# Reordered halves, turns and routing, and low parts of the last down weights on GpSimd, in a two-layer Perceiver kernel

## The diff under test

In the first attention GpSimd and ScalarE make the low and high parts of the next key and value weights inside the last probability tiles and no longer behind them; TensorE takes part of a key chunk before it turns the maxima, the rest before it spreads them, and turns keys between products of the fourth key chunk instead of the values' products. In the second block some turns stand later or earlier between other products, and batch 0's router runs inside batch 1's products. In the first expert block the products of batch 1 for the second step come before the first step's turns. In the last block the low parts of the down weights are made by GpSimd instead of VectorE.

```diff
             def half(n, weights=lambda: None, splits=lambda: None):    # GpSimd
...
-                sum_probs(n + 1, range(NT // 2, NT))
+                sum_probs(n + 1, range(NT // 2, 11))
+                weights()
+                sum_probs(n + 1, range(11, NT))
                 splits()
-            half(-1, lambda: (weights_low(0), context_low(0, 0)))
-            half(0, lambda: (context_low(0, 1), context_low(0, 2)))
-            half(1, lambda: (context_low(0, 3), weights_low(1)))
+            half(-1, lambda: weights_low(0), lambda: context_low(0, 0))
+            half(0, splits=lambda: (context_low(0, 1), context_low(0, 2)))
+            half(1, lambda: weights_low(1), lambda: context_low(0, 3))
...
+            def down_low(step, par, src, n):
+
+                pool.wait_ge(dnH_ready, step + 1)
+                nc.gpsimd.tensor_tensor(dnL[par][:, 0:n], src, dnH[par][:, 0:n].bitcast(F32),
+                                        ALU.subtract).then_inc(dnL_ready, 1)
+
+            def down_block(step, c):
+                lo, hi = BLOCKS[c]
+                down_low(step, (c + 1) % 2, dn1[:, lo:hi], hi - lo)
+
...
             rsqrt(rstd[:, 0:B], var[:, 0:B], B).then_inc(rstd_ready, 1)
+            down_low(0, 0, dnsh[:], SHW // P)
             for c in range(1, NCH):
                 gate_up_low(c + 1, (c + 1) % 2, gu1[c], 2 * CW)
+                down_block(c, c - 1)
             with pool.Fori(1, E1 // IT) as i:
                 for c in range(NCH):
                     gate_up_low(NCH * i + c + 1, (c + 1) % 2, gu1[c], 2 * CW)
+                    down_block(NCH * i + c, (c + NCH - 1) % NCH)
+            down_block(E1 // CH, NCH - 1)
...
                     key_squares(n + 2, 3)      # ScalarE, half
+                    weights()
                     exps(n + 1, range(13, NT))
...
-            half(-1, lambda: (weights_high(0), context_high(0, 0)))
+            half(-1, lambda: weights_high(0), lambda: context_high(0, 0))
...
-            swiglu(1, range(FB))
+            swiglu(1, range(0, 6))
+            router_tanh(0)
+            swiglu(1, range(6, FB))
...
-            swiglu(1, range(0, 2))      # VectorE
             add_batch(3, 0, CO[0])
             normal_stats(0)
-            swiglu(1, range(2, 4))
+            swiglu(1, range(0, 2))
             normal_tokens(0)
-            swiglu(1, range(4, 5))
+            swiglu(1, range(2, 3))
             copy_batch(6, 0)
             split_batch(0)
-            swiglu(1, range(5, FB))
+            swiglu(1, range(3, 6))
+            route(0)
+            swiglu(1, range(6, FB))
...
-            route(0)
             products0(0, 0, range(1))
+            route(1)
             products0(1, 1, range(1))
-            route(1)
             products0(0, 0, range(1, B))
...
-            down_low(0, 0, dnsh[:], SHW // P)      # VectorE, last block
-            split_down(1, 0)
...
-                if dn_next is not None:      # VectorE, step6
-                    split_down(step + 2, dn_next)
...
                 key_chunk(n + 2, 0)      # TensorE, after_scores
+                key_chunk(n + 2, 1, [0])
                 transpose_maxima(n + 1)
-                key_chunk(n + 2, 1, [0])
                 if n >= 0:
                     spread_reciprocals(n)
+                key_chunk(n + 2, 1, [1])
                 spread_maxima(n + 1)
-                key_chunk(n + 2, 1, [1])
                 key_chunk(n + 2, 2, turns=range(0, GH))
-                key_chunk(n + 2, 3, turns=() if fills else range(GH, 2 * GH))
-                for i, f in enumerate(fills):
-                    value_fill(f, n + 2, range(GH, 2 * GH) if i == 0 else ())
+                key_chunk(n + 2, 3, turns=range(GH, 2 * GH))
+                for f in fills:
+                    value_fill(f)
...
-            for j in range(0, 7):
+            for j in range(0, 9):
                 value_tile(n, j)
             turn_batch(hx, 2, 0)
...
+            swiglu(0, 7)
             turn_batch(yt, 5, 1)
-            swiglu(0, 7)
...
+                if f == 2:
+                    turn_batch(xn, 6, 0)
                 if f == 4:
-                    turn_batch(xn, 6, 0)
-                if f == 6:
                     pe.wait_ge(xT_ready, 6)
...
                 last.then_inc(t0_done, 1)      # TensorE, step0
-                if more:
-                    gate_up0(e + 1, 1 - par, batches)
+                if more and ahead:
+                    gate_up0(e + 1, 1 - par)
...
             gate_up0(0, 0, range(1, B))
-            step0(0, 0, first=True, batches=range(1, B))
+            gate_up0(1, 1, range(1, B))
+            step0(0, 0, first=True, ahead=False)
```

## The computation

```python
x = x + L0_xattn(norm(x), ctx)      # 16 heads, 4 kv heads of 128, context 2048: rms norm of q and k, softmax
x = x + L0_attn(norm(x), ...)       # cumulative gates, then u * silu(g) @ w_out.T
x = x + L0_ffn(norm(x), ...)        # shared expert + the best of 8 experts (router: argmax, sigmoid of the max)
x = x + L1_xattn(norm(x), ctx, ...) # decayed scan of the context, layer norm
x = x + L1_attn(norm(x), ...)       # rotary, causal window, 16 heads
x = x + L1_ffn(norm(x), ...)        # shared expert + 6 of 32 experts, width 176:
#   logits = xf @ w_router ; combine = weights of the chosen experts
#   routed = sum over e of combine[:, e] * (silu(xf @ gate_w[e]) * (xf @ up_w[e])) @ down_w[e]
```

## The kernel as it stood

| what | value |
|---|---|
| time, median of 3 runs | 702.52 us (700.83 to 706.88) |
| profiled execution: its own time, its span | 696.32 us, 694.5 us |
| TensorE busy (PE) | 639.1 us, 92% |
| VectorE (DVE) | 496.5 us, 71% |
| GpSimd (POOL) | 358.7 us, 52% |
| ScalarE (ACT) | 325.1 us, 47% |
| chain that ended last, by engine | PE 65%, DVE 13%, POOL 9%, ACT 6%, issue 6% |

### Profiler output for the unedited kernel

The page is one execution under the profiler, slowest core; times in us unless marked ns, Lnnn a source line. Parts: engine busy times, 40 slices in busy tenths (PEclk is TensorE's granted clock), DMA queues, the critical chain, the costliest instruction groups (busy, mean ns, idle before and its releaser), DMA issues.

```text
span 694.5 us, 9539 instructions
## 1 busy us (share of the span) xinstructions
PE 639.1 (92%) x3212; PEld 482.4 (69%) x3212; DVE 496.5 (71%) x876; ACT 325.1 (47%) x743; POOL 358.7 (52%) x251
## 2 busy tenths in 40 slices
PE   7898998999989999999998999798889988999997
PEld 5566556667666676766765678687646668989997
DVE  4577887788867878878789645665666746675664
ACT  2555833918338182553804433464026634555552
POOL 3648797797767777576766203351100303545350
PEclk9999999999999999999999999999999999999999
DMA  9700000001000023003300070600700102544400
GB/s 316 259 1 1 0 1 0 1 0 31 1 0 1 2 105 138 1 0 122 132 6 0 1 288 10 293 0 4 314 1 1 42 1 63 182 147 166 151 0 16
DMA packets 12521, 48.62 MB, mean 70 GB/s; under 512 B 1856, under 2 KB 2240, under 8 KB 11200
## 3 DMA queue, kind: packets, MB, share of 16 engines
q1 hardware_dynamic: 11776, 46.79, 18.1%
q10 hardware_dynamic: 704, 1.32, 0.6%
HBM read 47.84 MB, written 0.26 MB: 69 GB/s over the span
## 4 chain that ended last, share of the span: by engine, by line
PE 65%; DVE 13%; POOL 9%; ACT 6%; issue 6%; DMA 1%; DVEq 0%; SPq 0%; POOLq 0%; ACTq 0%
PE ps L1634 11%; POOL psums L482 6%; PE ps L1907 6%; PE ps L1909 5%; PE ps L1908 5%; PE ps L1900 3%; PE ps L1622 3%; PE ps L1623 3%; PE ps L1621 3%; PE ps L1675 2%; PE ps L1808 2%; PE ps L1604 2%; PE ps L1542 2%; PE ps L1545 1%; PE ps L2013 1%
## 5 line engine op out<-in xcount | busy, mean ns | idle before, releaser
L482 POOL TENSOR_TENSOR psums<-psums,S 128x512 f32<-128x512 f32 x108 | 140.7, 1303 | 14.3
L1634 PE MATMUL ps<-S,V 128*128 128x512 f32 x256 | 128.8, 592 | 0.0
L1011 DVE SCALAR_TENSOR_TENSOR S<-ps,krstd,maskT 128x512 f32<-128x512 f32 x128 | 95.8, 750 | 44.3 <-PE ps L1623 37.8
L1621 PE MATMUL ps<-QH,KH 128*128 128x512 f32 x128 | 92.1, 719 | 0.8 <-DVE S L1011 0.8
L1037 DVE TENSOR_TENSOR S<-S,ps 128x512 f32<-128x512 f32 x128 | 79.2, 680 | 8.2 <-PE ps L1647 8.2
L563 POOL TENSOR_TENSOR guL<-gu,guH 128x1408 fp32r<-128x1408 f32 x16 | 51.5, 3217 | 64.4 <-ACT guH L829 64.4
L660 ACT ACTIVATE S<-S 128x512 f32<-128x512 f32 x128 | 73.5, 638 | 7.0 <-DVE S L1037 7.0
L1001 DVE TENSOR_TENSOR ps<-ps,S 128x512 f32<-128x512 f32 x104 | 71.7, 690 | 0.0
L466 POOL TENSOR_TENSOR KL<-K,KH 128x512 fp32r<-128x512 f32 x32 | 44.6, 1402 | 43.4 <-ACT K L597 29.8
L1401 DVE TENSOR_TENSOR dnL<-dn,dnH 128x768 fp32r<-128x768 f32 (+1 forms) x16 | 37.0, 2310 | 29.1 <-ACT dnH L884 29.1
L1634 PEld LDWEIGHTS ps<-S,V 128*128 128x128 f32 x256 | 46.5, 189 | 13.9 <-issue 5.3
(11 more groups left out here) (271 smaller groups left out, 1623.3 us busy)
## 6 DMA issues: line engine op xcount, KB each, us to landing
gu<-in_gu SPq DMA_DIRECT2D x16, 704.0 KB, 5.0
dn<-in_down SPq DMA_DIRECT2D x12, 384.0 KB, 3.1
ctxF<-in_ctxT SPq DMA_DIRECT2D x8, 512.0 KB, 12.0
wo<-in_wo SPq DMA_DIRECT2D x2, 2048.0 KB, 13.2
w<-in_w SPq DMA_DIRECT2D x1, 2560.0 KB, 8.5
d<-in_d SPq DMA_DIRECT2D x1, 2304.0 KB, 14.8
wsw<-in_wsw SPq DMA_DIRECT2D x1, 2048.0 KB, 7.5
w<-in_w SPq DMA_DIRECT2D x1, 2048.0 KB, 7.2
```

What stands on the lines that cost most here:

```text
L482: nc.gpsimd.tensor_tensor(psums[n % 2][:], S[:, 0, :] if j == 1 else psums[n % 2][:], S[:, j, :], ALU.add).then_inc(psum_step, 1)
L1011: nc.vector.scalar_tensor_tensor(out=S[:, j, :].rearrange("p (h q) -> p h q", h=GH), in0=SC[j % 3][:].rearrange("p (h q) -> p h q", h=GH), ...
L1621: mm(SC[j % 3][:], KH[:, keys], QH[:], start=True, stop=False)
L1634: last = mm(PO[:], V[n // 2 % 2][:, j, n % 2, :], S[:, j, :], start=(j == 0), stop=(j == NT - 1))
```

## Measured

The edit saved 2.4% of the run time.

The changed kernel takes 682.16 us (median of 4 runs, 680.66 to 683.86); the kernel before took 701.67 us in the same comparison (4 runs, 699.76 to 706.88). The two medians lie 19.5 us apart. The ratio that the comparison gives, which is not the quotient of the two medians, is 0.9758 with a 95% interval of 0.972 to 0.9796, so about 17.0 us less (14.3 to 19.6 by the interval). The two profiled spans differ by less: 694.5 us before, 681.3 us after, 13.2 us.

The account below looks back on a forecast made before the run. TensorE was taken as the bound, busy 639 of 694.5 us. Terms 4.4 + 1.4 + 1.5 + 3.5 + 2.5 + 1 = 14.3 us, less about a third, left 9 us: 693.5 us predicted, range 687 to 701.

Parts of the forecast that it names:

- the last block's down subtractions: Last stage: VectorE's 2.36 us down-weight subtractions go to GpSimd; 3.5 us of TensorE's 4.8 us wait for low parts counted.
- TensorE's order after the scores: Attention: the key chunk moved ahead of the turned maxima fills most of 2.8 us of waits; 1.5 us counted.
- The weights' part: Attention's first half: weights' low parts moved ahead of five GpSimd sums; 4.4 us of waits and about 1.4 us of slow products.
- those waits should go: Attention's first half: TensorE's two waits for the weights' low parts, 4.4 us, vanish with the weights ahead of five sums.
- the wait for the maximum: Attention: 2.8 us of TensorE waits, mostly filled by the moved key chunk; 1.5 us counted because maxima reach VectorE later.
- The concern that later maxima would cost VectorE time: Attention: maxima reach VectorE later, so only 1.5 us was counted against 2.8 us of waits.
- The first expert block: First expert stage: route leaves the path and second step's products fill the 2.5 us wait for h; 2.5 us counted.
- the new wait for the turned h: First expert stage: a wait for the turned h appears; no separate size given, 2.5 us gain still counted.
- The moved turns: The reordered turns were to give perhaps 1 us.
- The discount: Whole sum: about a third of 14.3 us should come back as new waits, which leaves 9 us.
- The feared side: Last stage: GpSimd and VectorE slow each other, down subtraction 4.4 us, sixteen steps grow 13 us, 706 us; slower 0.06.
- the 1.8 us of the estimate: Last stage: GpSimd's 768-column down subtraction takes about 1.8 us, fitting in 3.6 us idle before each 3.22 us subtraction.

## Review

### Why the prediction was too small

The forecast was 693.5 us, 9 us less, in a range of 687 to 701 us. The kernel took 682.16 us against 701.67, 19.5 us less by the medians and about 17 by the ratio (14.3 to 19.6). The main cause is the last block's down subtractions, moved from VectorE to GpSimd: with that part alone the kernel took 691.48 us against 700.68 (ratio 0.984, interval 0.976 to 0.992). The second is TensorE's order after the scores: with it alone 692.94 us (0.988, 0.981 to 0.996); the two intervals overlap. The forecast fell short because it gave these two parts 5 us where they are worth 12 by the traces, overlooked a chance meeting of two engines, and then took a third off the sum.

- **The last block was counted at half its worth.** The forecast took 3.5 us of the 4.8 us that TensorE's products are shown to wait for the hidden tokens' low parts. The block became 7.0 us shorter (114.40 to 107.44 us with that part alone), 5.5 us net of what it costs ahead of the block. The size stood in another row: the weight-load queue's idle time in the block fell from 8.3 us to 1.1, 7.2 us. The busy time drawn for the same 749 products fell too, from 106.57 to 103.91 us; the profile notes that the ends of matmuls are modelled, so a short gap behind one may be drawn as busy in part. The mechanism was right: at 647.05 us VectorE began a down subtraction that took 3.11 us, beside a GpSimd subtraction from 646.11 to 649.33 us, and the next h, the hidden tokens' low parts and TensorE came behind it.
- **A meeting that the profiled run before did not have was missed.** VectorE's route of the last block (the short steps that choose the experts) and GpSimd's third gate and up subtraction can meet, and then a 0.22 us step of the route takes 3.09 us. Making GpSimd wait for the route, with nothing else changed, brought the median from 703.49 to 696.56 us (ratio 0.992, interval 0.989 to 0.996). Of five profiles with VectorE's work ahead of the route unchanged, two show the meeting, both at a granted clock of 1.00 over the block's first products, and three a miss, the kernel before among them, at 0.50. That most executions of the kernel before meet is inferred from that gain and from its timed runs, of which 13 of 17 lie above the group of the profiled one; no timed run of it that met was traced. The change takes two subtractions, 0.95 and 0.68 us, from VectorE ahead of the route, and both profiles with them on GpSimd show the route done 1.6 us and more ahead of the subtraction, both at 0.50.
- **The weights' part brought nothing.** The forecast counted 4.4 us of waits and 1.4 us of slow products. With that part alone the kernel took 701.89 us (ratio 1.001, interval 0.996 to 1.006). GpSimd's sums, 1.3 us each without a pause, are what the first half ends on: with the 2.38 us for the weights ahead of the last five of them, TensorE waited 3.1 us for the sums, where it had waited 3.3 us for the weights. The step that failed is "those waits should go": work was moved on an engine that was itself the limit.
- **The order after the scores was counted for one wait of three effects.** The forecast gave 1.5 us for the wait for the maximum. With that order alone the attention became 6.7 us shorter, measured from the last maxima of its first half, with 1.15 to 1.25 us in each of the last three halves that have key chunks. In one of them 0.6 us was wait for the maximum and 0.5 us wait for ScalarE's copy of the first values; the third effect, turns that now stand between long products instead of short ones, is argued from the small rest and not shown. The waits for the copy, 3.1 us in six, stood in the list of waits and were not tied to the moved key turns. The concern that later maxima would cost VectorE time didn't come true: the stretch of value tiles behind each of these three turns stayed at 28.4 us.
- **The first expert block came out right, in part by luck.** 2.5 us were forecast and 2.5 measured (13.89 to 11.41 us). The wait of 2.5 us for h went, and the new wait for the turned h, which was foreseen but given no price, took 1.5 us; the products, now at a granted clock of 1.00 instead of 0.88, gave 1.4 us back. The moved turns gave nothing instead of 1 us.
- **The discount was wrong.** Before it, the sum was 14.3 us, the lower edge of the measured 14.3 to 19.6. A third was taken off for new waits that no row named. New waits did appear, but the stretches above are measured with theirs in them; outside these stretches the one that was traced is 1.5 us, as the first down subtraction on GpSimd stretches the normalisation from 0.74 to 2.21 us. That the sum came near is luck: errors cancelled in part, 5.8 us too much for the weights and 1 us for the turns, 7.2 us too little for the other two (7.0 - 1.5 instead of 3.5, 6.7 instead of 1.5), and the meeting, 5.3 us, was not in it. The parts as measured, 7.0 - 1.5 + 6.7 + 2.5 and 5.3 us for the meeting, make 20.0 us; with the interval of that last term, 2.6 to 8.1 us, it is 17.3 to 22.8, which agrees with the 14.3 to 19.6 without settling how much of it the meeting is.
- **The feared side did not come.** In the strongest case against, GpSimd's down subtraction was to take 4.4 us, beside a VectorE that slows it, a figure that no row gave; it took 1.85 us, and the 1.8 us of the estimate, by its rate in the longer subtraction, held.

### What to carry to other kernels

Before moving work within an engine's list, see whether that engine ends the stage: if it does, the wait only changes its name. When one profiled run is faster than all timed runs, sort the timed runs by granted clock and look for two chains of which one just passes the other, and ask what happens when they meet. Read a gap of TensorE in the weight loads too, and follow buffers back when placing a filler: a turn between the wrong products can hold up another engine's copy.

### What the runs showed of the hardware

Three kinds of VectorE instruction whose tensors lie in SBUF waited here beside a GpSimd subtraction and did not merely run slower. The route's step ran from 578.52 to 581.61 us, while GpSimd's subtraction ran from 578.38 to 581.53. A down subtraction ended 0.83 us behind GpSimd's (650.16 and 649.33 us), where it takes 0.95 us alone. The two instructions of the normalisation, 0.74 us together when alone, took 2.21 us beside a GpSimd subtraction of 1.80 us. The profile draws each as a long instruction, not as a wait. Instructions with one operand in PSUM were not held: the hidden tokens' low parts took 543 ns on average before and 547 after, when GpSimd's busy time in the block rose from 46.58 to 74.65 us:

```profile
L1466 DVE TENSOR_TENSOR hTL<-ps,hTH 128x384 fp32r<-128x384 f32 x24 | 12.1, 543 | 1.8 <-ACT hTH L880 1.8
```

```profile
L1472 DVE TENSOR_TENSOR hTL<-ps,hTH 128x384 fp32r<-128x384 f32 x24 | 12.1, 547 | 1.8 <-ACT hTH L898 1.8
```

The Trainium skill says on its page "SBUF — State Buffer" (section "SBUF: two separate sides") that the port pair which the two engines share is an exclusive lock, and that of a GpSimd instruction and a VectorE one in a 2-port mode, or with two SBUF inputs against a GpSimd one that reads SBUF, the one that "starts first gets the pair for the whole instruction; the other fully blocks". The trace agrees: GpSimd's subtraction began 0.14 us ahead of the route's step, which ended 0.08 us behind it. VectorE's down subtraction over 768 columns shows the price: 0.95 us alone, 2.36 us on average in the loop beside GpSimd.

```profile
570.39 0.95 DVE L1401 TENSOR_TENSOR dnL<-dnsh,dnH 128x768 fp32r<-128x768 f32 x1
```

A slow clock can hide such a meeting. In the profiled run before, TensorE's first gate and up products took 0.52 us each at a granted clock of 0.50, the lower of its two levels, and GpSimd's subtraction began 8.1 us after the router's exponential; in the profile where it met the route they took 0.34 us at 1.00, and it began 6.5 us after.
